# Layer 0 of a graph network kernel: the order of TensorE's products, and the banks in which features are turned

**Profile.** How to read it: one execution, slowest core, us unless ns; L and a number is a source line. 1 busy time by engine, 2 the same in 40 slices (tenths; PEclk the granted TensorE clock), 3 DMA queues, 4 the chain that set the end, 5 groups by cost and what they waited for, 6 DMA issues and landing times. The chain is left out here.

```text
span 905.7 us, 13322 instructions
## 1 busy us (share of the span) xinstructions
PE 787.2 (87%) x4007; PEld 595.6 (66%) x4008; DVE 606.9 (67%) x1193; ACT 323.9 (36%) x502; POOL 179.0 (20%) x186
## 2 busy tenths in 40 slices
PE   3887787786998999999987999999999589988297
PEld 1443343465776777757755787887777489978175
DVE  8899899863445857755475623266999755739764
ACT  0998897511112203112026665230000132235510
POOL 0243333132222212221030101001444100220000
PEclk9999999999979989799895999999999889999599
DMA  1455555443200000000030005030000002000023
GB/s 38 87 82 100 119 101 72 99 105 90 93 1 0 0 0 0 0 0 1 2 114 26 1 1 207 3 140 0 1 0 0 1 1 71 0 1 1 0 109 118
DMA packets 24167, 40.40 MB, mean 45 GB/s; under 512 B 7532, under 2 KB 14281, under 8 KB 24127
## 3 DMA queue, kind: packets, MB, share of 16 engines
q1 hardware_dynamic: 19105, 26.17, 8.6%
q0 software_dynamic: 3072, 8.39, 6.8%
q10 hardware_dynamic: 1950, 5.33, 1.8%
HBM read 23.18 MB, written 8.33 MB: 35 GB/s over the span
## 5 line engine op out<-in xcount | busy, mean ns | idle before, releaser
L843 PE MATMUL B<-right,left 125*128 (+2 forms) x417 | 92.7, 360 | 19.9 <-DVE right L521 10.9
L397 POOL DMA_DIRECT2D totals<-block_out x64 | 54.5, 970 | 117.4 <-DMA totals<-block_out 61.9
L843 PEld LDWEIGHTS B<-right,left 125*128 (+1 forms) x417 | 38.1, 101 | 57.9 <-issue 28.6
L521 DVE TENSOR_SCALAR right<-iota_h,record 125x1250 f16 (+1 forms) x139 | 75.6, 544 | 0.0
L2077 PE MATMUL H<-qT_high,guT_high 128*128 128x250 f32 (+1 forms) x240 | 69.5, 290 | 1.6 <-DVE qT_low L1747 1.6
L937 PE MATMUL Y<-WT_high,xT_high 128*125 128x512 f32 x160 | 68.4, 428 | 0.0
L2077 PE MATMUL H<-qT_low,guT_high 128*128 128x250 f32 (+1 forms) x240 | 68.0, 283 | 0.0
L2077 PE MATMUL H<-qT_high,guT_low 128*128 128x250 f32 (+1 forms) x240 | 67.9, 283 | 0.0
L937 PE MATMUL Y<-WT_high,xT_low 128*125 128x512 f32 x160 | 65.6, 410 | 0.0
L937 PE MATMUL Y<-WT_low,xT_high 128*125 128x512 f32 x160 | 65.5, 409 | 0.0
L369 POOL TENSOR_TENSOR rstd<-veps,mhalf 125x2 f32<-125x2 f32 x20 | 19.3, 966 | 229.9 <-DVE veps L584 229.8
(11 more groups left out here) (283 smaller groups left out, 1900.2 us busy)
## 6 DMA issues: line engine op xcount, KB each, us to landing
totals<-block_out POOLq DMA_DIRECT2D x64, 128.0 KB, 3.9
out<-X SPq DMA_DIRECT2D x20, 250.0 KB
w1raw<-in_L_gnn_W SPq DMA_DIRECT2D x4, 1024.0 KB, 8.8
ct_dram<-ct_stage ACTq DMA_DIRECT2D x10, 312.5 KB
X<-in_x SPq DMA_DIRECT2D x6, 500.0 KB
X<-in_x ACTq DMA_DIRECT2D x4, 500.0 KB
CT<-ct_dram SPq DMA_DIRECT2D x2, 937.5 KB
GU<-in_L_ffn_w_gate SPq DMA_DIRECT2D x1, 1536.0 KB, 6.2
```

Of the source, the lines that this page charges most:

```text
L397: pool.dma_start(totals[lanes, par], block_out[32 * part - 32:32 * part, q], accum_op=ALU.add).then_inc(added_up[par][q], 16)
L521: return dve.tensor_scalar(right[odd][:, slot, :].rearrange("p a d -> p (a d)"), iota_h[0:P, 0:N], record[:, bass.ds(t, 1), 1:2].rearrange ...
L843: ins = pe.matmul(out[:, at:at + size], lhs, right[odd][:, slot, at:at + size].rearrange("p a d -> p (a d)"), start=start, stop=stop)
```

**Starting point.**

| | before |
|---|---|
| median of 3 runs | 906.99 us (905.54 to 907.22) |
| profiled execution, its own time | 907.53 us |
| span of the profile | 905.7 us |
| mean granted TensorE clock in the span | 0.934 |
| TensorE busy in the span | 787.2 us (87%) |
| VectorE / ScalarE / GpSimd busy | 606.9 / 323.9 / 179.0 us |
| TensorE busy in one body, 299.4 to 358.7 | 56.27 of 59.30 us |

**Computes.**

```python
x = x + _L0_gnn_ref(_layernorm(x), edge_weight, bias, edge_index)   # W scattered from edges; xn @ W.T + bias
x = x + _L0_ffn_ref(_layernorm(x)[None], ...)[0]

def _L0_ffn_ref(...):           # D, H, M, E, K = 1024, 256, 64, 8, 2
    flat = sigmoid(xn @ enc_W + enc_b)
    cont = flat @ s2c_W + s2c_b
    logits = tanh(cont @ rW1 + rb1) @ rW2 + rb2
    ...                         # top 2 of 8 experts -> gates
    h = relu(einsum('nm,emh->enh', cont, We1) + be1)
    expert_out = einsum('enh,ehm->enm', h, We2) + be2
    moe = einsum('enm,ne->nm', expert_out, gates)
    spikes = sigmoid(moe @ c2s_W + c2s_b)
    return layernorm(sigmoid(spikes @ dec_W + dec_b)) * ln_g + ln_b
```

**Patch.**

- The second part of the next pair's gnn product (part 1) is cut in three: chunks 0 to 2 after the s2c product, 3 to 5 between the We1 products, 6 and 7 after them. Before, all of it stood after the s2c product.
- The features of the pair after next (m) are turned for the gnn in body p, two banks before the decoder and two between its halves. Before, those of pair n were turned beside the encoder of the body that used them. Pair 1's are turned in the prologue.
- The second features are turned in banks Y0 and Y1, those of the gnn's results, with a semaphore of their own. The encoder's first half waits for the chunks it takes, not for all of them.
- VectorE and ScalarE take the turned banks in the order that follows.

The core of the diff:

```diff
@@ -599,7 +595,7 @@
                 if meanwhile is not None:
                     meanwhile()
                 if not is_first(p):
-                    wait_at(dve, tr_ready, fill(p, k) - 4)
+                    wait_at(dve, tr_ready[k - 1], 4 * p)
                 wait_at(dve, rstd_ready[k - 1], p + 1)
                 for s in range(2):
                     ins = apply(p, k, s, xn[:, s, :], tile_of(X, 2 * p + s))
@@ -633,9 +629,9 @@
 
                 wait_at(dve, f_ready, 12 * p + 1)
                 for j in range(4):
-                    wait_at(dve, tr_ready, fill(p, 2) + j + 1)
+                    wait_at(dve, tr_ready[1], 4 * p + j + 1)
                     dve.tensor_copy(xT2[:, 2 * j:2 * j + 2, :].rearrange("p a n -> p (a n)"),
-                                    TR[j % 2][:, 0:2 * PAIR]).then_inc(tr_free[1], 1)
+                                    Y[j % 2][:, 0:2 * PAIR]).then_inc(tr_free[1], 1)
 
             first_step = Steps(dve, steps_first, 0)
             for b in range(5):
@@ -669,9 +665,9 @@
                 for part in range(4):
                     add_gnn(0, part)
                 added(0)
-                normalise(step, 0, 2)
+                normalise(step, 0, 2, lambda: remainder_xn1(1, (0, 1)))
+                remainder_xn1(1, (2, 3))
                 evacuate_xn2(0)
-                remainder_xn1(1)
                 dve.wait_ge(deg_in, 16)
                 dve.tensor_reduce(deg_most[:, :], deg[:, :], AX.X, ALU.max).then_inc(deg_found, 1)
 
@@ -762,18 +758,25 @@
                 if n is not None:
                     add_gnn(n, 3)
                     added(n)
-                    normalise(step, n, 2, lambda: decoded(p, (0, 1)))
+
+
+                    def meanwhile():
+                        if m is not None:
+                            remainder_xn1(m, (0, 1))
+                        decoded(p, (0, 1))
+
+                    normalise(step, n, 2, meanwhile)
                 else:
                     last_counts()
                     early_remainder(0)
                     decoded(p, (0, 1))
+                if m is not None:
+                    remainder_xn1(m, (2, 3))
                 decoded(p, (2, 3))
                 if n is None:
                     early_remainder(1)
                 if n is not None:
                     evacuate_xn2(n)
-                if m is not None:
-                    remainder_xn1(m)
                 norm(step, p, 3, lambda s: dec[:, s, :], lambda s: wait_at(dve, dec_done, 4 * p + 2 * s + 2))
 
                 for s in range(2):
@@ -911,33 +914,33 @@
                 wait_at(pe, xn_ready[k - 1], p + 1)
                 for j in banks:
 
-                    if j >= 2:
+
+                    if j >= 2 or (k == 1 and not is_first(p)):
                         wait_at(pe, tr_free[k - 1], 4 * p + j - 1)
-                    elif k == 2:
-                        wait_at(pe, tr_free[0], 4 * p + j + 3)
-                    elif not is_first(p):
-                        wait_at(pe, tr_free[1], 4 * p + j - 1)
+                    bank = (TR, Y)[k - 1][j % 2]
                     for c in range(2):
                         for s in range(2):
                             at, f = PAIR * c + P * s, 128 * (2 * j + c)
-                            ins = pe.transpose(TR[j % 2][:, at:at + P], xn[:, s, f:f + 128], ident[0:P, 0:P])
-                    ins.then_inc(tr_ready, 1)
-
-            def gnn(p, part, by_banks=False):
+                            ins = pe.transpose(bank[:, at:at + P], xn[:, s, f:f + 128], ident[0:P, 0:P])
+                    ins.then_inc(tr_ready[k - 1], 1)
+
+            def gnn(p, part, inner=range(KD), by_banks=False):
 
                 s, half = part // 2, part % 2
                 if part == 0 and not by_banks:
 
                     wait_at(pe, tr_free[0], 4 * p + 4)
-                wait_at(pe, y_free, 4 * p + part + 1)
-                for k in range(KD):
+                if inner[0] == 0:
+                    wait_at(pe, y_free, 4 * p + part + 1)
+                for k in inner:
                     if by_banks and k % 2 == 0:
                         pe.wait_ge(tr_free[0], k // 2 + 1)
                     for m, (a, b) in enumerate(PARTS):
                         ins = pe.matmul(Y[half][0:P, :], xT1[a][:, k, P * s:P * s + P],
                                         WT[b][:, k, 512 * half:512 * half + 512],
                                         start=(k == 0 and m == 0), stop=(k == KD - 1 and m == 2))
-                ins.then_inc(y_ready, 1)
+                if inner[-1] == KD - 1:
+                    ins.then_inc(y_ready, 1)
 
             def use(p, u):
 
@@ -977,19 +980,17 @@
                         turn_counts(last + 1, part, there=BANDS + 1 + part)
                 pe.wait_ge(block_copied, BANDS + 2)
                 pe.wait_ge(evacuated, 3 * CHUNKS + 2)
+                turn(1, 1)
 
             def body(p, n, m):
                 turn(p, 2)
-                if n is not None:
-                    turn(n, 1, (0, 1))
                 pe.wait_ge(w_in, 16 * LOADS)
-                wait_at(pe, tr_free[1], 4 * p + 4)
                 f = use(p, 0)
-                for m in range(2):
-                    if m == 1 and n is not None:
-                        turn(n, 1, (2, 3))
+                for c in range(2):
                     for k in range(KD):
-                        ins = pe.matmul(f[:, PAIR * m:PAIR * m + PAIR], encW[:, k, 128 * m:128 * m + 128], xT2[:, k, :],
+                        if c == 0 and k % 2 == 0:
+                            wait_at(pe, tr_free[1], 4 * p + k // 2 + 1)
+                        ins = pe.matmul(f[:, PAIR * c:PAIR * c + PAIR], encW[:, k, 128 * c:128 * c + 128], xT2[:, k, :],
                                         start=(k == 0), stop=(k == KD - 1))
                 ins.then_inc(f_ready, 1)
                 if n is not None:
@@ -1000,16 +1001,20 @@
                     ins = pe.matmul(f[0:M1, 0:PAIR], s2cW[:, k, :], flatT[:, k, :], start=(k == 0), stop=(k == 1))
                 ins.then_inc(f_ready, 1)
                 if n is not None:
-                    gnn(n, 1)
+                    gnn(n, 1, range(0, 3))
                 left_bank(p, 1)
                 f = use(p, 2)
                 pe.matmul(f[0:M1, 0:PAIR], rW1s[:, :], contT[:, :], start=True, stop=True).then_inc(f_ready, 1)
                 for u in range(4):
+                    if u == 2 and n is not None:
+                        gnn(n, 1, range(3, 6))
                     f = use(p, 3 + u)
                     for e in range(2):
                         ins = pe.matmul(f[:, PAIR * e:PAIR * e + PAIR], We1s[:, 2 * u + e, :], contT[:, :],
                                         start=True, stop=True)
                     ins.then_inc(f_ready, 1)
+                if n is not None:
+                    gnn(n, 1, range(6, KD))
                 left_bank(p, 2)
                 f = use(p, 7)
                 for s in range(2):
@@ -1035,13 +1040,17 @@
                     gnn(n, 3)
                 left_bank(p, 10)
                 f = use(p, 11)
-                for m in range(2):
-                    ins = pe.matmul(f[:, PAIR * m:PAIR * m + PAIR], c2sW[:, 128 * m:128 * m + 128], moeT[:, :],
+                for c in range(2):
+                    ins = pe.matmul(f[:, PAIR * c:PAIR * c + PAIR], c2sW[:, 128 * c:128 * c + 128], moeT[:, :],
                                     start=True, stop=True)
                 ins.then_inc(f_ready, 1)
+                if m is not None:
+                    turn(m, 1, (0, 1))
                 left_bank(p, 11)
                 pe.wait_ge(late_in, 16 * LATER)
                 for part in range(4):
+                    if part == 2 and m is not None:
+                        turn(m, 1, (2, 3))
                     s, half = part // 2, part % 2
                     wait_at(pe, dec_free, 4 * p + part + 1)
                     for k in range(2):
@@ -1238,16 +1247,15 @@
                 act.wait_ge(consts, 2)
                 for sem in ct_out:
                     act.wait_ge(sem, 16 * (CHUNKS // 2) + 16)
+                round_xn1(1)
 
             def body(p, n, m):
                 take_sigmoids()
-                if n is not None:
-                    round_xn1(n)
                 act.wait_ge(w_in, 16 * LOADS)
                 f = computed(p, 0)
-                for m in range(2):
-                    ins = act.activation(flatT[:, m, :], f[:, PAIR * m:PAIR * m + PAIR], ACT.Sigmoid,
-                                         bias=encb[:, m:m + 1])
+                for c in range(2):
+                    ins = act.activation(flatT[:, c, :], f[:, PAIR * c:PAIR * c + PAIR], ACT.Sigmoid,
+                                         bias=encb[:, c:c + 1])
                 ins.then_inc(f_done[0], 1)
                 f = computed(p, 1)
                 act.activation(contT[:, :], f[0:M1, 0:PAIR], ACT.Identity, bias=s2cb[:, :]).then_inc(f_done[1], 1)
@@ -1265,11 +1273,13 @@
                     first_counts()
```

(17 more changed lines are left out.)

**Outcome.** The kernel now needs 2.7% less time.

| | before | after |
|---|---|---|
| median of the runs compared | 906.69 us (905.54 to 907.22, 4 runs) | 882.53 us (880.81 to 883.59, 4 runs) |
| ratio, 95% interval | | 0.9733 (0.9713 to 0.9754) |
| profiled execution: its own time, span | 907.53, 905.7 us | 880.81, 879.0 us |
| mean granted TensorE clock in the span | 0.934 | 0.953 |
| TensorE busy | 787.2 us | 770.0 us |

The account below looks back on a forecast made before the run. The prediction took TensorE as the bound in the four layer 0 bodies with gnn products. Waits 6, prologue 1, switches minus 1 and clock 6 made 12 us off 907: 895 us, range 886 to 904.

Parts of the forecast that it names:

- The lower clock cost 3 us in each body: Gnn and We2 products after the small products: at granted clock 0.51 they lose about 3 us in each body.
- Half of it would come back: Four bodies: gnn pieces among We1 products shorten the quiet stretch, We2 stays unbroken; 1.5 us times four, 6 us.
- The waits, 6 us in the bodies: TensorE's waits for the sigmoid, copies out of turning banks and hT: 1.5 us won in each of four bodies.
- the extra switches between large and small products: On TensorE: each new switch costs back some tenths, minus 1 us.
- One microsecond in the prologue: Prologue: the first turning falls into idle time, 1 us more won.
- VectorE still paces the four banks of xn2: Copies out of xn2's turning banks: VectorE takes 1.26 us for two banks, so half of that wait stays.
- The strongest way to the other side: Body start: TensorE waits for two 0.68 us VectorE subtractions, lower clock moves onto gnn; 911 us, slower given 0.05.
- 6 of the rest: Forecast gain outside the clock: 6 us of waits in the bodies, plus 1 in the prologue, minus 1 for switches.

**Why the prediction was wrong.**

The forecast was 895 us, 12 us less, with a range of 886 to 904. The kernel took 882.5, 24 less. The direction was right, and so was where the time lay, in TensorE's waits and in the stretches at the lower clock. The step that failed is how much of the clock comes back: half of it was forecast, on the ground that We2 still runs unbroken, and all of it came back.

The main cause of the outcome: before, the granted clock of TensorE fell to its lower level in the run of small products (We1, rW2, We2) of four bodies, and stayed there into the next gnn part. The pieces of gnn among those products keep it at 1.00. From the first We2 product to c2s TensorE needed 75.6 us in the four bodies before and 60.0 after, for the same work and with next to no idle time, which is 15.6 of the 26.7 us between the two profiled spans. With the second gnn part put back whole the kernel took 897.8 us, 15 more than the change; with the pieces alone added to the kernel before it took 889.2, 17 less than before. The rest of the change, the turning around the decoder and the own banks, is worth 8.5 us by the medians (906.3 to 897.8). Of these 17 and 8.5 us the profiled executions show 12.4 and 8.1 ahead of the fifth body; what they show beyond it lies where all the kernels do the same work. With the pieces alone 5.5 us went again in two bodies, behind casts on VectorE that ran beside additions on GpSimd (2.3 us each and not 0.17); in the whole change none does.

Point by point:

- **The lower clock cost 3 us in each body.** Mis-sized. It cost 3.1 to 4.8 us (stretches of 18.1 to 19.8 us against 15.0), 3.9 in the mean. The forecast took a We2 duration of 4.83 us for one at the full clock and set 6.79 against it. At the full clock the same products take 3.71 us. The granted clock of that stretch was to be had from the profile before: 0.75, not 1.00. The gnn products behind We2 were put too low as well, at 1.3 us: two of the 12 records counted in that window are the last of We2. Nine gnn products took 3.9 us there and 2.2 after the change, so they had lost 1.8.

```profile
315.40:320.00 4.60, 4.59 (x32) 4.60 (x33) 4.20 (x12) 0.21 (x1) 3.95 (x2) 0.75 0.00 0
```

- **Half of it would come back, since We2 still runs unbroken: 6 us.** Wrong, and the largest miss. All of it came back, 15.6 us, with the clock at 1.00 in all four bodies. rW2 and We2 in one run, some 4 us, did no harm when gnn products stood ahead of them. With thin pieces of three gnn matmuls (0.7 us) between the We1 products and between We1 and rW2 the kernel took 881.4 us, with five of the eight chunks between We1 and rW2 and none between the We1 products 879.9; with one thin piece between the We1 products and none ahead of rW2 it took 898.2. So the place ahead of rW2 counted in these runs; a thin piece there alone was not run.
- **The waits, 6 us in the bodies.** Too low. The waits ahead of We1's second half, rW2 and We2 (for hT, once for the logits), 0.84 us in each of the first two bodies, 2.8 in all four, went entirely; from c2s to the next body's s2c the bodies gave 1.7, 1.6, 1.5 and 1.1 us, 5.8 in all. Together 8.6, less about 0.8 that the extra switches between large and small products cost back (1 was forecast).
- **One microsecond in the prologue.** It was 3.2. The first turning of pair 1's features and its conversion left the first body's encoder, as forecast, but with two turnings of 1.0 us and the wait between them.
- **VectorE still paces the four banks of xn2, and half of that wait stays.** The pacing was right, the half was not: some two thirds stay, 0.7 us in each of the first two bodies, where the copies had held TensorE for 1.0.
- **The strongest way to the other side, subtractions ahead of the apply of xn2 holding TensorE at each body's start.** It did not come about: TensorE waited for the apply once, 0.2 us, in the prologue.

In sum the forecast had 6 us of clock and 6 of the rest; there were 15.6 and 11.1.

In the kernel before, the clock fell after idle times of no more than 0.38 us, and with the waits for hT filled by small products it still fell in two of four bodies, with no idle time in the run of small products ahead of it. The Trainium skill, "TensorE: Matmul & The Clock Gate", section "HAM oscillation — how this bites in real kernels", tells of a clock that falls in the gaps between bursts, and section "A second HAM failure mode: psum-queue depth-cycling" of one that falls through short idle times between groups of matmuls. The trace agrees with neither as the only cause here; it shows the clock falling under a TensorE that was busy, with products of 64 rows (We1) or 64 columns (We2).

What stays open is why the small products let it fall. With those fillers the clock fell in two bodies and not in four, and the kernel was no slower for some 8 us of added work (0.9911 of the kernel before, against 0.9916 without the fillers), so the short idle times, or the work that replaced them, seem to play a part. The fillers also made the run of small products longer, and each count of falls is of one profiled execution. Whether the 64 rows, the 64 columns, the share of weight loads or the sum of all count was not tried apart.

**What to carry to other kernels.**

Read the granted clock of a long run of small products, and of the large ones behind it, before its waits: a run that looks 100% busy can take longer than it need, here 18.1 to 19.8 us for 15.0. If there is large work without a dependency on that run, put a little of it among the small products, and try the places one by one: here 0.7 us in each of two places were worth as much as an even split, and so was one larger piece between We1 and rW2, while 0.7 us between the We1 products alone was worth nothing. For the price of the lower clock take the duration of the same product from a stretch whose granted clock reads 1.00, not the fastest one in sight.

**What the runs showed of the hardware.**

- In the kernel before, the granted clock fell after TensorE had been busy 5.0 of 5.8 us with rW1, We1 and rW2 products, at the start of We2 or, in other bodies, some 2 us into it or already in rW2.
- A cast of 125 x 16 numbers on VectorE takes 0.17 us, and 2.34 us beside an addition of 125 x 1024 on GpSimd. In the kernel before with only the gnn part cut in pieces, such casts stood ahead of idle times of TensorE of 2.0 us in one body and 1.6 in another, and in the first the clock fell as well (0.91 in that stretch).
